# Row norm of an edge pass: GpSimd's power for each tile in place of ScalarE's square root for four tiles

**Trace summary.** One profiled execution on the slowest core, in us unless ns is written; L12 is line 12 of the kernel. 1 busy time (PEld: TensorE's weight loads), 2 busy tenths in 40 slices (PEclk: granted clock), 3 DMA queues, 4 the chain that ended last, 5 costly groups with the idle time before them and its releaser, 6 DMA issues. The chain is left out here.

```text
span 6242.6 us, 107569 instructions
## 1 busy us (share of the span) xinstructions
PE 4458.6 (71%) x22420; PEld 3156.7 (51%) x22420; DVE 4214.2 (68%) x18561; ACT 2600.7 (42%) x6718; POOL 4090.0 (66%) x5008
## 2 busy tenths in 40 slices
PE   7666665399987777788799996777767777666610
PEld 2222222277765555566566664555556666555510
DVE  8766665666654444455599997778766666599920
ACT  0122221277753333212244443888855555444410
POOL 0455555566667777677666664667667777677767
PEclk9999998699975555677799998888889999855555
DMA  0000000266632222344311111555532222222222
GB/s 7 0 0 0 0 0 6 87 220 220 219 122 81 81 82 81 99 119 121 92 47 47 48 48 50 174 174 171 177 122 82 82 82 82 66 76 75 76 79 81
DMA packets 548649, 542.26 MB, mean 87 GB/s; under 512 B 96294, under 2 KB 402578, under 8 KB 548132
## 3 DMA queue, kind: packets, MB, share of 16 engines
q1 hardware_dynamic: 447780, 361.56, 18.4%
q0 software_dynamic: 100352, 175.05, 10.1%
HBM read 258.86 MB, written 295.61 MB: 89 GB/s over the span
## 5 line engine op out<-in xcount | busy, mean ns | idle before, releaser
L367 POOL DMA_INDIRECT pairs_dram<-so_travels,so_place x392 | 381.3, 973 | 358.6 <-DVE so_got L251 262.9
L1095 ACT COPY e_totsb<-e_tot 128x128 f32<-128x128 f32 x980 | 256.5, 262 | 730.2 <-PE e_tot L1089 708.4
L345 ACT COPY so_base<-so_run 128x392 f32<-128x392 f32 x392 | 190.6, 486 | 842.5 <-PE so_run L307 673.4
L1072 PE MATMUL e_krow<-ident,key 128*128 128x128 f32 x1960 | 501.6, 349 | 36.0 <-DVE e_totsb L1056 36.0
L303 PE MATMUL so_pick<-so_base,so_lo_t 128*128 128x392 f32 x784 | 389.1, 581 | 184.7 <-DVE so_got L251 182.3
L1089 PE MATMUL e_tot<-e_totsb,e_carry 128*128 128x128 f32 x1960 | 502.3, 349 | 0.0
L1060 POOL DMA_INDIRECT e_XX<-out,index x392 | 385.7, 984 | 136.7 <-issue 66.4
L1079 DVE TENSOR_SCALAR e_same<-e_krow,key 128x128 f32<-128x128 f32 x980 | 336.7, 344 | 204.1 <-PE e_krow L1072 200.8
L1072 PEld LDWEIGHTS e_krow<-ident,key 128*128 128x128 f32 x1960 | 418.2, 264 | 36.9 <-DVE e_totsb L1056 36.9
L1557 PE MATMUL e_rel<-w_rel,e_HT 128*128 128x512 f32 x784 | 384.9, 613 | 65.5 <-DVE e_PM L1483 65.4
L1089 PEld LDWEIGHTS e_tot<-e_totsb,e_carry 128*128 128x128 f32 x1960 | 418.8, 264 | 0.0
(11 more groups left out here) (411 smaller groups left out, 15270.5 us busy)
## 6 DMA issues: line engine op xcount, KB each, us to landing
n_X<-in_x SPq DMA_DIRECT2D x97, 256.0 KB
h_dram<-n_H SPq DMA_DIRECT2D x97, 256.0 KB
x_dram<-n_X SPq DMA_DIRECT2D x97, 256.0 KB, 2.1
g_dram<-n_G SPq DMA_DIRECT2D x97, 256.0 KB, 2.5
o_dram<-n_O SPq DMA_DIRECT2D x97, 256.0 KB, 3.2
n_O<-o_dram SPq DMA_DIRECT2D x97, 256.0 KB
n_X<-x_dram SPq DMA_DIRECT2D x97, 256.0 KB
xh_dram<-n_X SPq DMA_DIRECT2D x97, 256.0 KB
```

The lines of the kernel that those rows point to most:

```text
L367: pool.indirect_dma_start(k.pairs[o], bass.IndirectOffsetOnAxis(ap=place[q][:, 0:1], axis=0), travels[q][:, :], None).then_inc(put_out[q], 16)
L1072: pe.matmul(banks[b % 2][:, 0:P], self.k.key[:, self.o, t + 1:t + 2].to_broadcast([P, P]), self.k.ident[:, :], start=True, stop=True).then ...
L1095: act.copy(self.totsb[b][:, :], banks[b % 2][:, 0:C]).then_inc(self.w["totsb"], 1)
```

**Timings so far.**

| | before |
|---|---|
| median of 3 runs | 6244.4 us (6243.91 to 6246.22) |
| profiled execution: time, span | 6244.4 us, 6242.6 us |
| busy over the span: PE, DVE, ACT, POOL | 71%, 68%, 42%, 66% |
| indirect transfers issued by POOL to `out` in this pass | 196, 1016 ns each |
| ACT table loads in this pass, in 4750 to 5800 us | 89, 1283 ns each |
| stretch 5000 to 5200 us, inside the pass: busy PE, DVE, ACT, POOL | 154.14, 127.46, 101.57, 152.52 us |
| the same stretch: granted TensorE clock, share of DMA engines | 1.00, 0.28 |

**Task.**

```python
row, col = (edge_index[0], edge_index[1])
msg_in = jnp.concatenate([x[row], x[col]], axis=-1)
h = jax.nn.silu(msg_in @ wm1 + bm1)
messages = h @ wm2 + bm2
aggr = jax.ops.segment_sum(messages, row, num_segments=x.shape[0])
upd_in = jnp.concatenate([x, aggr], axis=-1)
u = jax.nn.silu(upd_in @ wu1 + bu1)
out = u @ wu2 + bu2
y = x + out
mu = jnp.mean(y, axis=-1, keepdims=True)
var = jnp.var(y, axis=-1, keepdims=True)
yn = (y - mu) * jax.lax.rsqrt(var + EPS)
return yn * gamma + beta
```

**Change tried.** The norm of each tile is done by `PowerNorm`: VectorE takes mean and variance, GpSimd adds EPS and raises to the power -0.5, one column per tile. The last matmul uses the plain weights (`rows3[:, 6]`, `wu2`, `ident`), so VectorE subtracts the mean in the step that multiplies by gamma, now one stage later and just ahead of the residual sum. The group of four, ScalarE's square root and the two VectorE operations of the group are gone. The scatter comes 8 steps behind the gather.

```diff
@@ -1973,14 +1973,10 @@
         L = LONG
         sb = lambda name, shape, count=L: [ctx.enter_context(nc.sbuf_tensor(f"e4_{name}{b}", shape, F32))
                                            for b in range(count)]
-        p = EdgePass(nc, ctx, "e4", k, 1, "hT ht m sm mt q qq u su ut y six mv xb yg x3", "",
+        p = EdgePass(nc, ctx, "e4", k, 1, "hT ht m sm mt q qq u su ut y" + PowerNorm.steps("b") + "xb yg x3", "",
                      "s_in d_in x_out", L)
         w = p.w
-
-        quad = lambda name, width: [ctx.enter_context(nc.sbuf_tensor(f"e4_{name}{b}", [P, 4, width], F32)) for b in range(4)]
-        mv, ve, iv, rs = quad("mv", 2), quad("ve", 1), quad("iv", 1), quad("rs", 1)
-        quad_ve, quad_iv, quad_rs = (ctx.semaphore("e4_" + n) for n in ("quad_ve", "quad_iv", "quad_rs"))
-        six = sb("six", [P, 6])
+        lnB = PowerNorm(nc, ctx, "e4", k, w, 1, p.turn, "x3", "b")
         XS, XD = sb("XS", [P, 2 * C]), sb("XD", [P, 2 * C])
         HT = sb("HT", [C, 2, P])
         SM, MT, QQ, SU, UT = (sb(n, [P, C]) for n in ("SM", "MT", "QQ", "SU", "UT"))
@@ -1998,10 +1994,13 @@
         @block.gpsimd
         def _(pool):
             def step(i, b0):
-                if at := s.at(12, i, b0):
+                if at := s.at(8, i, b0):
                     t, b, n = at
                     w.done(pool, "x3", n)
                     p.scatter(pool, k.out, XB[b][:, :], t, b, "x_out")
+                if at := s.at(7, i, b0):
+                    t, b, n = at
+                    lnB.power(pool, b, n)
                 if at := s.at(0, i, b0):
                     t, b, n = at
                     w.freed(pool, "xb", n)
@@ -2009,7 +2008,7 @@
                     w.freed(pool, "hT", n)
                     p.gather(pool, XD[b][:, :], k.XH, 1, t, b, "d_in")
 
-            s.each(pool, step, 12)
+            s.each(pool, step, 8)
             w.drain(pool, "x_out", T)
 
         @block.vector
@@ -2017,19 +2016,24 @@
             p.start(dve)
 
             def step(i, b0):
+                if at := s.at(8, i, b0):
+                    t, b, n = at
+
+                    w.done(dve, "b_rs", n)
+                    w.freed(dve, "x3", n)
+                    dve.scalar_tensor_tensor(YG[b][:, :], y[b % 2][:, 0:C], lnB.mv[b][:, 0, 0:1], k.spread[:, 2, :],
+                                             ALU.subtract, ALU.mult).then_inc(w["yg"], 1)
+                    w.done(dve, "yg", n)
+                    w.done(dve, "xb", n)
+                    dve.scalar_tensor_tensor(XB[b][:, :], YG[b][:, :], lnB.rs[b][:, 0:1], XB[b][:, :],
+                                             ALU.mult, ALU.add).then_inc(w["x3"], 1)
                 if at := s.at(7, i, b0):
                     t, b, n = at
                     w.drained(dve, "x_out", b, n)
                     dve.tensor_tensor(XB[b][:, :], XS[b][:, 0:C], k.spread[:, 3, :], ALU.add).then_inc(w["xb"], 1)
                     w.done(dve, "y", n)
-                    w.freed(dve, "mv", n)
-                    dve.bn_stats(six[b][:, :], y[b % 2][:, 0:C]).then_inc(w["six"], 1)
-                    w.freed(dve, "x3", n)
-                    dve.tensor_tensor(YG[b][:, :], y[b % 2][:, 0:C], k.spread[:, 2, :], ALU.mult).then_inc(w["yg"], 1)
-                    w.done(dve, "six", n)
-                    if t >= 16:
-                        dve.wait_ge(quad_ve, t // 4 - 3)
-                    dve.bn_aggr(mv[t // 4 % 4][:, t % 4, :], six[b][:, :]).then_inc(w["mv"], 1)
+                    lnB.stats(dve, y[b % 2][:, 0:C].rearrange("p (a c) -> p a c", a=1), b, n)
+                    lnB.mean(dve, b, n)
                 if at := s.at(6, i, b0):
                     t, b, n = at
                     w.done(dve, "su", n)
@@ -2041,38 +2045,17 @@
                     w.done(dve, "q", n)
                     w.freed(dve, "tot", n)
                     dve.tensor_tensor(QQ[b][:, :], q[:, 0:C], k.cb[:, :], ALU.add).then_inc(w["qq"], 1)
-                if (at := s.at(7, i, b0)) and at[0] % 4 == 3:
-                    t, b, n = at
-                    Q = t // 4
-                    w.done(dve, "mv", n)
-                    if Q >= 4:
-                        dve.wait_ge(quad_iv, Q - 3)
-                    dve.tensor_scalar(ve[Q % 4][:, :, 0], mv[Q % 4][:, :, 1], EPS, None, ALU.add).then_inc(quad_ve, 1)
                 if at := s.at(3, i, b0):
                     t, b, n = at
                     w.done(dve, "sm", n)
                     w.freed(dve, "q", n)
                     dve.scalar_tensor_tensor(MT[b][:, :], m[:, 0:P], k.bm1_col[:, :], SM[b][:, :], ALU.add, ALU.mult)\
                         .then_inc(w["mt"], 1)
-                if (at := s.at(7, i, b0)) and at[0] % 4 == 3:
-                    t, b, n = at
-                    Q = t // 4
-                    dve.wait_ge(quad_ve, Q + 1)
-                    if Q >= 4:
-                        dve.wait_ge(quad_rs, Q - 3)
-                    dve.reciprocal(iv[Q % 4][:, :, 0], ve[Q % 4][:, :, 0]).then_inc(quad_iv, 1)
-                if at := s.at(12, i, b0):
-                    t, b, n = at
-                    dve.wait_ge(quad_rs, t // 4 + 1)
-                    w.done(dve, "yg", n)
-                    w.done(dve, "xb", n)
-                    dve.scalar_tensor_tensor(XB[b][:, :], YG[b][:, :], rs[t // 4 % 4][:, t % 4, :], XB[b][:, :],
-                                             ALU.mult, ALU.add).then_inc(w["x3"], 1)
                 if at := s.at(2, i, b0):
                     t, b, n = at
                     p.masks(dve, [krow, krow], t, b, n)
 
-            s.each(dve, step, 12)
+            s.each(dve, step, 8)
 
         @block.scalar
         def _(act):
@@ -2096,14 +2079,8 @@
                     w.done(act, "hT", n)
                     w.freed(act, "y", n)
                     act.copy(HT[b][:, :, :].rearrange("c s p -> c (s p)"), hT[:, 0:2 * P]).then_inc(w["ht"], 1)
-                if (at := s.at(7, i, b0)) and at[0] % 4 == 3:
-                    Q = at[0] // 4
-                    act.wait_ge(quad_iv, Q + 1)
-                    if Q >= 4:
-                        w.done(act, "x3", 4 * (Q - 3))
-                    act.activation(rs[Q % 4][:, :, 0], iv[Q % 4][:, :, 0], ACT.Sqrt).then_inc(quad_rs, 1)
-
-            s.each(act, step, 7)
+
+            s.each(act, step, 6)
 
         @block.tensor
         def _(pe):
@@ -2113,12 +2090,12 @@
                 if at := s.at(7, i, b0):
                     t, b, n = at
                     w.done(pe, "ut", n)
-                    w.freed(pe, "yg", n, 2)
-
-                    pe.matmul(y[b % 2][:, 0:C], k.ones3[:, :], k.rows_out[:, 0, :], start=True, stop=False,
+                    w.freed(pe, "x3", n, 2)
+
+                    pe.matmul(y[b % 2][:, 0:C], k.ones3[:, :], k.rows3[:, 6, :], start=True, stop=False,
                               skip_group_check=True)
-                    pe.matmul(y[b % 2][:, 0:C], UT[b][:, :], k.w_out[:, 0, :], start=False, stop=True, skip_group_check=True)
-                    pe.matmul(y[b % 2][:, 0:C], HT[b][:, 0, :], k.w_out[:, 1, :], start=False, stop=True,
+                    pe.matmul(y[b % 2][:, 0:C], UT[b][:, :], k.wu2[:, :], start=False, stop=True, skip_group_check=True)
+                    pe.matmul(y[b % 2][:, 0:C], HT[b][:, 0, :], k.ident[:, :], start=False, stop=True,
                               skip_group_check=True).then_inc(w["y"], 1)
                 if at := s.at(6, i, b0):
                     t, b, n = at
```

**Predicted.** GpSimd's queue of indirect transfers was taken to bound the fourth edge pass; 196 x (0.84 + 0.28) = 220 us more, with some 10 us perhaps returned by the shorter chain, gave 6450 us, range 6395 to 6540.

**Outcome.** Slower: a run takes 2.8% more time than it did.

| | before | after |
|---|---|---|
| median | 6245.31 us (4 runs) | 6419.89 us (6417.73 to 6422.51, 4 runs) |
| ratio to before, 95% interval | | 1.028 [1.0262, 1.0298] |
| profiled execution, span | 6242.6 us | 6415.6 us |
| busy DVE, ACT, POOL over the span | 4214.2, 2600.7, 4090.0 us | 4237.9, 2478.7, 4269.3 us |
| the fourth edge pass, first gather to the next pass's first | 4661.64 to 5446.68: 785.0 us | 4661.56 to 5621.85: 960.3 us |

The kernel is 174.6 us slower. In the profiled executions the span grew by 173.0 us and the one pass that was changed by 175.3 us, so the rest of the kernel moved by no more than 2.3 us.

The account below looks back on a forecast made before the run.

Parts of the forecast that it names:

- GpSimd sets the pace before: Fourth edge pass: GpSimd's queue of one scatter and two gathers, each with a 0.30 us gap, takes 3.92 us per tile.
- The price of the power on one column: GpSimd, between scatter and gathers: from 1.04 us for four columns and 0.16 us per column, one column should take 0.56 us.
- The addition was set at 0.20: GpSimd's small addition per tile: 0.20 us; with the power and 0.08 us between the two, 0.84 us per tile.
- An extra gap of 0.28 us in front of the next transfer: Transfer behind the small operations: half the excess of the sorting stage's 0.87 us gap over 0.30, 0.28 us per tile.
- VectorE's, ScalarE's and TensorE's savings are off the path: Fourth edge pass: TensorE, VectorE and ScalarE are busy only 3.0, 2.5 and 2.0 us per tile, so removing their work saves no time.
- No new wait: Changed pass: GpSimd needs about 5.0 us per tile, VectorE makes the statistics in under 2 us, so no new wait.
- the ten us expected from it: Scatter's 17.3 us wait for VectorE's residual tile: some 10 us may go with the chain of 8 steps, not 12.
- The clock: If TensorE's granted clock fell from 1.00 to half, its 3.0 us per tile would near 5.5 and add some 100 us.
- The share of about 60%: TensorE's share of the time in the changed pass was to fall from 77% to about 60%.
- The strongest case against the forecast: Operations fit into 0.90 us of gaps per tile, shorter chain returns its wait: about 6230 us; chances faster 0.03, same 0.02.

**Why the prediction was right, and where a term was off.**

The main cause of the loss: in this pass GpSimd, which issues three indirect transfers per tile without a pause (3.92 us per tile, with gaps of 0.30 us that nearly all have no releaser but issue), is the engine that sets the pace, and the change gave it two more operations per tile. The addition took 0.265 us, the power 0.568 us, and with the idle time ahead of them they cost (163.1 + 19.0) / 196 = 0.93 us per tile, 182 us in all; the pass grew from 785.0 to 960.3 us and the kernel from 6245.31 to 6419.89 us. That it is GpSimd's time, and not the dependency, was shown from both sides. The same two operations, put into the kernel before on a spare column that nobody reads, cost 169.5 us (6421.29 against 6251.79 us, the kernel before on the chip of these runs). The changed kernel with the two operations taken off GpSimd (VectorE adds and inverts in their place, the root is left out) took 6239.35 us on the same chip, 12.4 us less than the kernel before.

- GpSimd sets the pace before: right. The period of 3.92 us is the sum of its own items, and it came back (3.85 us) as soon as the two operations were away.
- The price of the power on one column, 0.56 us, read from two other shapes of the same operation (1037 ns for four columns, 63.06 us for 392): right, 0.568 us was measured. The addition was set at 0.20 and took 0.265 us. With the idle time 0.84 us were forecast and 0.93 were measured, which with 196 tiles is 17 us more.
- An extra gap of 0.28 us in front of the next transfer, 55 us in the sum: this step failed. The gap shrank, from 0.30 to 0.19 us, and the gather behind it grew by 0.09 us (992 to 1085 ns on average), so the two nearly cancel (+18.3 and -16.2 us in the pass). The term was taken from the sorting stage, where a transfer starts 0.87 us after a small operation of GpSimd; there the program has the transfer wait for that operation by a semaphore. Once such a wait was put in front of the gather here, the gap rose to 0.76 us and the kernel by 131.7 us (one run). The Trainium skill, in "GPSIMD Engine Reference", section 2.1, Instruction dispatch, says that completion gates what waits on the operation's semaphore and does not hold back the next instruction of the engine; the two gaps of this kernel, 0.19 us without and 0.76 us with the wait, agree with that. The forecast was 206 us more and 174.6 us were measured. The operations were set 17 us too cheap, and the gap with its gather cost 2 us where 55 were set. That these two errors have opposite signs, and that the total came this near, is luck.
- VectorE's, ScalarE's and TensorE's savings are off the path: right. Removing the table loads alone (97, 124.5 us of ScalarE in this pass) took 7.4 us off the time (6245.43 against 6252.8 us), of which 5.9 us are shorter waits of the scatters for VectorE's residual tile, outside the steady part: 11.9 us of waiting fell to 8.3 at the end of the pass, where no gather is left to issue, and 4.5 to 3.1 at its first scatter. The Trainium skill, in "ScalarE: Activation LUTs", section "What ACT_TABLE_LOAD costs", gives 1283 ns for a load, as measured here (mean 1283 ns), and a drain of about 1.38 us beside it. No such drain shows here: ahead of this load stands a copy, behind it the square root, and from the copy's start to the root's start are 1.68 us, the sum of copy and load and 0.03 us. Ahead of all 49 loads in front of the roots ScalarE was idle for 0.9 us in sum.

```profile
5107.49 0.37 ACT L2098 COPY e_HT<-e_hT 128x256 f32<-128x256 f32 x1 [1.72 <-PE e_hT L2152]
5107.88 1.28 ACT L2104 ACT_TABLE_LOAD   x1
5109.17 0.20 ACT L2104 ACTIVATE e_rs<-e_iv 128x4 f32<-128x4 f32 x1
```

- No new wait: right in the steady part of the pass. A tile's statistics are ready before GpSimd has done its scatter (5104.41 and 5106.74 us in the tile that was followed). VectorE's 386.6 us of waiting for the power are idle time that it had to spare, as the kernel with the unused operations, where nobody waits for them, has the same period (4.81 us). At the end of the pass, which the forecast did not set apart, there is a new wait: with no gathers left, each of the last seven scatters waits 1.6 us, six of them for the statistics (9.5 us), because scatter, operations and VectorE's part now follow one another. Two rows of the end of the pass after the change, the first wait and the same one tile later:

```profile
5591.26 1.10 POOL L1066 DMA_INDIRECT out<-e_XB,index  x1 [1.61 <-DVE e_b_mv L756]
5594.86 1.09 POOL L1066 DMA_INDIRECT out<-e_XB,index  x1 [1.58 <-DVE e_b_mv L756]
```

  In sum this wait is 11.1 us where the scatters had waited 11.9 us there for VectorE's residual tile before, so the shorter chain (scatter 8 steps behind the gather in place of 12) gained next to nothing at the end. Of the ten us expected from it 7.3 us less idle time ahead of the scatters came, some 4 of them at the first scatter of the pass, which waited 4.5 us before and now has the usual gap of 0.30 us.
- The clock: the case in which it falls to half and TensorE sets the pace did not come. The share of about 60% of the time that was forecast for TensorE was too low. The granted clock fell from 1.00 to a mean of 0.85 between 5000 and 5200 us, between its two levels of 2.4 and 1.2 GHz, and TensorE was busy 148.80 us of 200 (74%) where it had been busy 154.14. In the run with the unused operations it was 0.84 at the same period of 4.8 us. In both GpSimd's items fill the period, so this clock cost nothing that shows.
- The strongest case against the forecast was that the two operations fit into the 0.90 us of gaps per tile. They did not: 0.79 us of gaps (0.19, 0.30, 0.30) stand ahead of the transfers of a tile, beside the operations.

**What to carry to other kernels.**

The issue of indirect transfers takes an engine's time. Before work is moved to the engine that issues them, add up its items per tile. Here they filled the period, and two operations on one column cost their full time, 0.93 us per tile. Where its work can't go elsewhere, give it fewer, wider calls: four columns at once took 72.8 us per pass where one at a time took 182, though both were slower here than ScalarE's root, whose 124.5 us of table loads were off the path. A long wait between two engines doesn't say by itself which one sets the pace; a run that does the suspected work with nobody waiting for it does. Before a gap read in another stage is carried over, see which waits the program has in front of it there: with such a wait the gather here started 0.76 us after the power, without it 0.19 us.

**What the runs showed of the hardware that I had not expected.**

- A transfer issued right behind an arithmetic operation of GpSimd starts 0.19 us after it instead of the 0.30 us behind another transfer, but takes 1.09 instead of 0.99 us on average; the sum is nearly the same. The cause was not looked for.
- The same transfer with a semaphore wait for that operation starts 0.76 us after it and takes 1.17 us: one such wait in each of 188 tiles cost 131.7 us (one run; 133.0 us of the pass in the profiled executions).
- TensorE's mean granted clock over the same 200 us of the pass lay between its two levels in every kernel with more work on GpSimd: 0.90 with four tiles at once (TensorE busy 157.00 us), 0.85 in the changed kernel (148.80 us), 0.84 with the unused operations (152.71 us) and 0.84 with the wait (135.09 us). With the two operations away it was 0.99 (155.00 us).
